# Issuing the first up weight and the router's weights from ScalarE's DMA queue in a two-FFN attention block

**Profile.** One profiled execution on the slowest core, in us unless ns is written; L12 is line 12 of the kernel. 1 busy time (PEld: TensorE's weight loads), 2 busy tenths in 40 slices (PEclk: granted clock), 3 DMA queues, 4 the chain that ended last, 5 costly groups with the idle time before them and its releaser, 6 DMA issues.

```text
span 103.3 us, 3122 instructions; the slowest of 8 cores (102.9 to 103.3 us)
## 1 busy us (share of the span) xinstructions
PE 97.7 (95%) x1226; PEld 79.3 (77%) x1226; DVE 76.8 (74%) x206; ACT 65.4 (63%) x125; POOL 46.1 (45%) x93
## 2 busy tenths in 40 slices
PE   5969999999999999999899999999999999999990
PEld 1347998999999867757766666665886999999990
DVE  5659899927667699999999898887805472876951
ACT  5147956993752162977676968969998922696100
POOL 7405954569796021162625634335186592400000
PEclk9999999999999999999999999999999999999999
DMA  2989998100000000000000000000000000000101
GB/s 53 146 198 294 327 276 200 48 0 0 0 10 0 0 0 6 3 0 6 0 6 0 0 6 0 6 0 3 6 0 0 0 6 0 0 0 0 51 6 51
DMA packets 2702, 4.42 MB, mean 43 GB/s; under 512 B 384, under 2 KB 1536, under 8 KB 2560
## 3 DMA queue, kind: packets, MB, share of 16 engines
q1 hardware_dynamic: 2688, 4.22, 16.0%
HBM read 3.96 MB, written 0.26 MB: 41 GB/s over the span
## 4 chain that ended last, share of the span: by engine, by line
PE 72%; DVE 16%; POOL 3%; issue 3%; DMA 3%; ACT 1%; DVEq 0%; POOLq 0%
PE ps L353 25%; PE ps L384 16%; PE ps L571 8%; DVE neg_max L1412 4%; PE ps L509 4%; PE ps L344 4%; DVE neg_max L1410 3%; DMA x_all<-in_x 3%; PE ps L460 2%; DVE neg_max L1409 2%; PE ps L395 2%; PE ps L581 2%; PE ps L323 1%; PE ps L435 1%; POOL rstd L909 1%
## 5 line engine op out<-in xcount | busy, mean ns | idle before, releaser
L353 PE MATMUL ps<-xf_parts,up_parts 128*128 128x256 f32 x216 | 30.2, 289 | 0.2 <-POOL up_parts L874 0.2
L353 PEld LDWEIGHTS ps<-xf_parts,up_parts 128*128 128x128 f32 x216 | 27.0, 189 | 0.9 <-POOL up_parts L874 0.7
L384 PE MATMUL ps<-c_downs,hid 128*128 128x128 f32 x144 | 18.0, 275 | 0.0
L1412 DVE TENSOR_REDUCE neg_max<-ps 128x2 f32<-128x768 f32 (+1 forms) x16 | 16.6, 1084 | 1.1 <-PE ps L470 1.0
L384 PEld LDWEIGHTS ps<-c_downs,hid 128*128 128x128 f32 x144 | 17.1, 192 | 0.1
L884 POOL TENSOR_TENSOR hid<-product,spread 128x512 f32<-128x512 f32 x10 | 12.7, 1279 | 8.6 <-ACT spread L1065 7.0
L1099 ACT ACTIVATE probs_b<-ps 128x1024 f32<-128x1024 f32 (+1 forms) x16 | 14.0, 921 | 2.3 <-PE ps L509 2.0
L1337 DVE TENSOR_TENSOR product<-ps,act 128x512 f32<-128x512 f32 x16 | 10.8, 686 | 3.0 <-PE ps L353 2.7
L1073 ACT ACTIVATE act<-ps 128x512 f32<-128x512 f32 (+1 forms) x20 | 10.6, 561 | 1.7 <-PE ps L353 1.7
L460 PE MATMUL ps<-stacked 32*128 32x256 f32 (+1 forms) x96 | 9.4, 317 | 0.6 <-DVE neg_max L1412 0.3
L509 PE MATMUL ps<-q_less,stacked 32*128 32x256 f32 (+1 forms) x96 | 9.5, 307 | 0.2
(11 more groups left out here) (116 smaller groups left out, 174.4 us busy)
## 6 DMA issues: line engine op xcount, KB each, us to landing
c_rows<-in_rows SPq DMA_DIRECT2D x1, 1026.0 KB, 13.3
probs_b<-in_w_up SPq DMA_DIRECT2D x4, 256.0 KB, 6.0
c_late<-in_late SPq DMA_DIRECT2D x1, 512.0 KB, 10.3
c_selectors<-in_selectors SPq DMA_DIRECT2D x1, 320.0 KB, 6.9
c_downs<-in_downs SPq DMA_DIRECT2D x1, 320.0 KB, 8.0
x_all<-in_x SPq DMA_DIRECT2D x2, 128.0 KB, 4.5
c_downs<-in_downs SPq DMA_DIRECT2D x1, 256.0 KB, 8.1
probs_b<-in_w_up SPq DMA_DIRECT2D x1, 128.0 KB, 3.6
```

The costliest lines, as they stand in the source:

```text
L353: last = mm(bank[:, i * HALF:(i + 1) * HALF], up_parts[a][:, ch, side, :], xf_parts[n][:, b, :], start=(e == 0), stop=(e == len(UP_TERMS) ...
L384: last = mm(out, hid[:, k % HID_SLOTS, j * HALF + i * P:j * HALF + (i + 1) * P], c["w_down"][:, UNITS[u][j], :], start=first, stop=(u == N ...
L1412: v.tensor_reduce(out[:, i], two[:, :, 0:(3 + i) * P], AX.X, ALU.max, negate=True).then_inc(s_max[p], 1)
```

**Starting point.**

| what | value |
|---|---|
| median of 3 runs | 105.24 us (105.01 to 105.42) |
| the profiled execution: its own time | 105.02 us |
| its span on the slowest core | 103.3 us |
| spans of cores 0 to 7 | 103.0, 103.3, 102.9, 102.9, 103.2, 103.3, 103.0, 103.3 us |
| granted TensorE clock, all cores | 1.0 (core 4: 0.999) |
| busy: PE, DVE, ACT, POOL | 95%, 74%, 63%, 45% |
| first L353 matmul of unit 1 (core 0, 1, 3, 5) | 8.87, 9.21, 8.85, 9.16 us |
| start and length of the 11 zero matmuls (core 1, core 5) | 1.25 and 4.10 us, 1.25 and 4.88 us |
| start of `features(0)` (core 1, core 5) | 6.17 us, 6.12 us |

**Reference program.**

```python
x = x + 0.5 * ffn(layernorm(x))        # same weights in both ffn calls
x = x + attn(layernorm(x))             # causal, 16 heads of 8, rotary with xpos scale, biases
x = x + 0.5 * ffn(layernorm(x))

def ffn(x):                            # 16 experts, top 2, and a shared one
    scores = softmax(x @ Wg.T)         # Wg: the router's weights, 16 x 128
    wk, idx = top_k(scores, 2)
    cw = sum(one_hot(idx, 16) * wk[..., None], axis=1)
    h = einsum('td,edh->teh', x, W1)   # up weights; split in u and g, h = u * silu(g)
    h = u * silu(g)
    z = einsum('te,teh,ehd->td', cw, h, W2)
    return z + gated_mlp(x @ Ws1) @ Ws2
```

**Patch.** The two loads are taken out of SyncE's program and put at the head of ScalarE's, ahead of its wait for `s_table` and its first activation. SyncE's next loads follow directly behind x of half 0. Sizes, destinations, semaphores and everything that waits for them stay as they are.

```diff
--- before.py
+++ after.py
@@ -820,8 +820,6 @@
         @block.sync
         def _(sp):
             sp.dma_start(x_all[:, tiles(0), :], x_dram[:, tiles(0), :]).then_inc(s_x[0], 16)
-            sp.dma_start(up_whole[:, 0:1], t["w_up"][:, 0:1]).then_inc(s_up[0], 16)
-            sp.dma_start(packs["first"][:], t["first"]).then_inc(s_first, 16)
             for u in range(1, NU):
                 chunks = slice(UNITS[u][0], UNITS[u][-1] + 1)
                 sp.dma_start(up_whole[:, chunks], t["w_up"][:, chunks]).then_inc(s_up[u], 16)
@@ -1110,6 +1108,8 @@
                 nc.scalar.copy(attn_t[h], bank_of["heads_t", h][:, 0:HALF].rearrange("p (i d) -> p i d", d=D)).then_inc(s_atf, 1)
 
 
+            sc.dma_start(up_whole[:, 0:1], t["w_up"][:, 0:1]).then_inc(s_up[0], 16)
+            sc.dma_start(packs["first"][:], t["first"]).then_inc(s_first, 16)
             sc.wait_ge(s_table, 1)
             nc.scalar.activation(table_out[:], table_in[:], ACT.Exp)
             up_high(0)
```

**Estimate beforehand.** The prediction took the head to be bound by the load of x, not by weights. Earlier weights gain about 0 and x's sharing adds 0.3 us: 105.24 + 0.3 = 105.5 us, range 104.8 to 106.1.

**Effect.** Slower: a run takes 1.3% more time than it did.

The changed kernel took 1.013 times as long as the kernel before, with a 95% interval of 1.0083 to 1.0177: slower by about 1.4 us on 105.38. The median of all its 6 executions was 108.09 us (105.96 to 109.37), against 105.38 for the kernel before (105.01 to 106.99). The ratio leaves out executions over 1.5% above the kernel's fastest, because now and then an execution, of the kernel before too, takes 115 us or more. Of the changed kernel that leaves only those of 105.96 and 107.52 us, and it hides a part of the loss, as the experiments show. The profiled execution took 108.85 us, with seven cores at 103.8 to 104.3 us and core 7 at 107.1 us. So cores 0 to 6 are compared with the cores of before, and core 7 is read for itself.

What follows compares the result with a forecast made beforehand.

Steps and rivals of the forecast that it cites:

- first term: Head of the kernel: x's load, with up unit 0 beside it on another queue, takes 0.3 us longer, likeliest.
- the size of the sharing: x's load at the head: 0.6 us for sharing with unit 0's 128 KB, from a store's 0.3 us; half likeliest.
- the load of x sets the head: Head: chain of waits runs from x's load, 2.60 us, through norm and transpose to TensorE at 9.21 us.
- allowed for core 5: Head, core 5: its zero matmuls end at 6.13 us, so it hides some of x's delay.
- earlier weights are worth nothing: Head: up unit 0 about 0.5 us, units 1 to 4 about 1 us earlier, off the path; gain about 0.
- the head passes to the end: Whole kernel: a later head moves the end almost one to one; core 1 has no slack.
- The way to the other side: Head and first FFN: queues drain on their own, x isn't slowed, 0.6 us of waits go, 104.6 us; faster 0.14.

**Why the prediction was wrong.**

It was forecast that the time stays within 0.5% (105.5 us, +0.3, in a range of 104.8 to 106.1); measured was 1.3% slower, and a median of 108.09 us. The direction of its first term was right, its size was not, and a second cost was not seen.

- **Main cause, the load of x comes later.** In the changed kernel the loads on ScalarE's queue run beside the load of x, the one load that the head waits for. The first instruction that needs x starts at 4.20 us instead of 3.04 (medians of eight cores). With the two loads held back until x has landed it started at 3.31, though the weights behind x were issued as early as in the changed kernel (that kernel took 113.13 us, since the two loads then landed 7.0 and 7.9 us after their issue). With an extra load of only 16 rows (3 KB) on the second queue it started at 3.14 and the time stayed (ratio 0.9994), so the delay is the price of what runs beside x. With only the 24 KB router's pack there it started at 3.87 (at most 0.3 us of that delay can be due to the loads behind x, issued sooner), with only the 128 KB unit 0 at 4.18.
- **The step that failed: the size of the sharing.** The prediction took x's added time from a store at the end of the kernel, where 64 KB more cost 0.3 us, so 0.6 us for all of unit 0's 128 KB, and held half of that, 0.3 us, for the likeliest; no row stood behind the halving. The medians moved by 1.16 us. The price by bytes was the wrong measure: x was 0.83 us later with 24 KB beside it. Nor was it a full rate divided by two: from 2.0 to 2.5 us, when x's data used to move at 220 to 247 GB/s, the engines of the eight cores moved 58 to 172 GB/s for both queues together. Why the two loads get going late stays open. The latest core counts as well: x's statistics started at 5.11 us on core 7, while the latest of before was 3.53.
- **The step that was missing: TensorE's clock.** TensorE fills the time until x is ready with 11 matmuls on zeros, sized for x as early as before. On core 7 of the changed kernel they end at 5.24 us, then nothing runs for 2.51 us, and the granted clock falls to half (0.50, that is 1.2 instead of 2.4 GHz) and is full again only after 14 us. With 16 zero matmuls and x just as late, the idle time was 1.16 us, the clock stayed full, and this core's span was 104.9 instead of 107.1 us. Idle time alone doesn't decide it: in one execution of a kernel with the same two loads one core kept its clock behind 1.80 us and another lost it behind 1.36. In the changed kernel 11 of 48 cores (eight in each of six executions) show a mean clock under 0.99, with 16 zero matmuls none of 48, and in the kernel before, in executions under 115 us, none of 200. By the Trainium skill, TensorE: Matmul & The Clock Gate, section "What's actually happening", the throttled clock is the default and activity releases it; the trace agrees, with 0.50 behind the idle 2.51 us.
- **What each is worth.** The one execution of the changed kernel in which every core kept its clock took 105.96 us, 0.6 us above the 105.38 of before. With 16 zero matmuls, where no core lost clock, the ratio is 1.0077 (1.0044 to 1.011), 0.8 us, but a part of that is the added zero matmuls themselves: on cores 4 and 6 they end at 7.71 and 7.55 us, while x alone would have let TensorE go on at an estimated 7.26 and 6.88 (2.64 us behind the first statistics, as on core 1 of the changed kernel). So the later x costs some 0.6 to 0.8 us. The clock costs about 1.5 us in the median of all executions, 108.09 against 106.55 us with 16 zero matmuls. The ratio of 1.013 can't be split so: it rests on two executions, of 105.96 and 107.52 us, and its interval overlaps that of 1.0077.
- **Right on some cores only: the load of x sets the head.** This was read on core 1. On cores 0, 2, 5 and 7 of the kernel before the 11 zero matmuls ended last (on core 0 at 6.05 us) and x was ready before, so they hide a part of its delay: on core 5 the first statistics start 1.01 us later and the long run of up matmuls only 0.50. The prediction had allowed for core 5.
- **Right: earlier weights are worth nothing.** It was said that the units' loads aren't on the path. On core 1 unit 2's cast used to wait 0.74 us for its load and now doesn't wait at all, and TensorE's run of 42 up matmuls starts later by as much as x's load is longer (0.65 and 0.64 us).
- **Right: the head passes to the end.** The long run of up matmuls started 0.65 us later on core 1, and its span grew by 0.6 us (103.3 to 103.9); on cores 0 to 6 the run started 0.50 to 1.40 us later and the span grew by the same within 0.1 us.
- **The way to the other side didn't happen.** It was that two queues don't disturb each other and that 0.6 us of waits go. They do disturb each other, even with only 24 KB on the second queue. The Trainium skill, DMA: Bandwidth & Descriptors, section "Issuing engines are not separate DMA queues", states that DMAs of all issuing engines run on the same 16 DMA engines and interleave, and that issuing from several saves only the time of issuing; the delay of x here agrees.

**What to carry to other kernels.**

Keep the second queue free of larger loads while the load that the critical path waits for is under way: here the second queue saved 0.48 us of issue time per load, and the load of x came 1.16 us later. Holding the others back until it has landed is no cure by itself, as they can then land very late behind a busy queue. Before moving a load to another queue, ask which load it will run beside, and don't price that by bytes alone. If the start of the real work on TensorE can move by a microsecond, check that the filler matmuls still reach it, since the clock can cost more than the delay did.

**What the runs showed of the hardware.**

- A load on the second queue can wait very long when the first one is busy: with unit 0 issued at 3.00 us, while four unit loads were being put on SyncE's queue behind x (1.29 to 3.17 us), it landed 7.0 us later, where it had taken 3.1 us at the head. On core 0 no packet of ScalarE's queue moved before 5 us, and from 3 to 10 us the core's DMA engines moved 233 GB/s, 1.6 MB, most of it for the other queue. The Trainium skill, DMA: Bandwidth & Descriptors, section "Queues, rings and completion order", says that each DMA engine takes turns between the queues that have work, a packet at a time. With equal turns by bytes unit 0's 128 KB would have been through when some 256 KB had moved, an estimated 1.1 us at 233 GB/s, and the trace doesn't show that. How the turns were dealt, no run here shows.
- A load that follows an activation in ScalarE's program was issued at 0.93 us, 1.17 us before that activation started (2.10): the activation's function table was loading from 0.80 to 2.08, and the load had no wait of its own. So its place behind the activation held this transfer back by only 0.14 us against the head of the program (0.79). The other way round the order counts: in the changed kernel, with the two issues first, the table load starts at 1.79 instead of 0.79 and the activation at 3.08 instead of 2.08. That cost nothing here, since the first cast waits for unit 0 until 3.87.
- By the medians of one trace each, x was 0.10 us later with 16 rows of 192 bytes beside it, 0.83 us with 128 such rows, 1.14 us with 128 rows of 1 KB and 1.16 us with both loads, where two traces of the same loads differ by 0.16.
